# Who normalises the rows: ACT in place of DVE at four more places

## What was changed

The normalisation of ATTN and FFN_2 of both batches moves from DVE to ACT: 32 of DVE's 40 operations. DVE makes `minus_mean` = -mean * rstd for 4 tiles in one operation, and ACT computes rstd * x + minus_mean, one operation a tile. DVE keeps FFN_1 of batch 0. `minus_mean` and its semaphore now exist once for each batch.

```diff
@@ -246,7 +246,7 @@
         mean_var = sb("mean_var", [P, BATCH, TB, 2])
         var_eps = sb("var_eps", [P, BATCH, TB])
         rstd = sb("rstd", [P, BATCH, TB])
-        minus_mean = sb("minus_mean", [P, TB])
+        minus_mean = sb("minus_mean", [P, BATCH, TB])
         xn = sb("xn", [P, BATCH, TB, D])
         xn_t = sb("xn_t", [P, BATCH, TB, P])
 
@@ -326,7 +326,7 @@
             logits_ok shifted_ok expo_ok picked_ok rank_ok
             expert_ok rows_ok xt_tr xt_ok up_w_pad up1_ok up3_ok silu_ok hid_ok
             y_ok ysb_ok qkv_ok roped_ok v_ok qk_ok q_tr qt_ok kv_ok sums_mm
-            times_ok parts_mm den_ok past_ok state_ok attn_ok attn_tr attnt_ok proj_ok x_ok own_v own_x summed_ok out_st v_ones minus_ok""".split()
+            times_ok parts_mm den_ok past_ok state_ok attn_ok attn_tr attnt_ok proj_ok x_ok own_v own_x summed_ok out_st v_ones""".split()
         S = {n: sem(n) for n in names}
         xs_in = [sem(f"xs_in{i}") for i in range(RING)]
         w_in = [sem(f"w_in{i}") for i in range(W_RING)]
@@ -337,6 +337,7 @@
         stats_ok, aggr_ok, var_ok, rstd_ok, xn_ok, xnt_tr, xnt_ok = (
             [sem(f"{n}{b}") for b in range(BATCH)]
             for n in ("stats_ok", "aggr_ok", "var_ok", "rstd_ok", "xn_ok", "xnt_tr", "xnt_ok"))
+        minus_ok = [sem(f"minus_ok{b}") for b in range(BATCH)]
         y_back = [[sem(f"y_back{b}_{i}") for i in range(GROUPS)] for b in range(BATCH)]
 
         FFN_1, ATTN, FFN_2 = range(3)
@@ -726,12 +727,12 @@
 
         @block.scalar
         def _(act):
-            def normalise_1(h):
-
-                act.wait_ge(S["minus_ok"], h + 1)
+            def normalise(b, norm, h):
+
+                act.wait_ge(minus_ok[b], 2 * norm + h + 1 - (2 if b == 0 else 0))
                 for t in range(h * HALF, (h + 1) * HALF):
-                    act.activation(xn[:, 1, t, :], x_sb[:, 1, t, :], ACT.Identity, bias=minus_mean[:, t:t + 1],
-                                   scale=rstd[:, 1, t:t + 1]).then_inc(xn_ok[1], 1)
+                    act.activation(xn[:, b, t, :], x_sb[:, b, t, :], ACT.Identity, bias=minus_mean[:, b, t:t + 1],
+                                   scale=rstd[:, b, t:t + 1]).then_inc(xn_ok[b], 1)
 
             def copy_norm(b, norm, h):
                 act.wait_ge(xnt_tr[b], 2 * norm + h + 1)
@@ -807,6 +808,7 @@
 
             def stage(b, k):
                 if NORMALISE <= k < FIRST_CHUNK:
+                    normalise(b, ATTN, k - NORMALISE)
                     copy_norm(b, ATTN, k - NORMALISE)
                 elif k == FIRST_CHUNK:
                     values(b, 0)
@@ -825,6 +827,7 @@
                 elif k == LAST_CHUNK:
                     copy_attn(b, TB - 1)
                 elif k in (NORMALISE_2, NORMALISE_2B):
+                    normalise(b, FFN_2, int(k == NORMALISE_2B))
                     copy_norm(b, FFN_2, int(k == NORMALISE_2B))
 
             def route(s, step):
@@ -846,7 +849,7 @@
                 if what == "normalise":
                     b, h = args
                     if b == 1:
-                        normalise_1(h)
+                        normalise(b, FFN_1, h)
                     copy_norm(b, FFN_1, h)
                 elif what == "route":
                     route(*args)
@@ -875,12 +878,12 @@
                 dve.wait_ge(S["gate_tr"], 1)
                 nc.vector.tensor_copy(gate_t[:, :], LOGITS[:, 0:E]).then_inc(S["gate_ok"], 1)
 
-            def minus_means(h):
+            def minus_means(b, norm, h):
 
                 half = slice(h * HALF, (h + 1) * HALF)
-                dve.wait_ge(rstd_ok[1], h + 1)
-                nc.vector.scalar_tensor_tensor(minus_mean[:, half], mean_var[:, 1, half, 0], -1.0, rstd[:, 1, half],
-                                               ALU.mult, ALU.mult).then_inc(S["minus_ok"], 1)
+                dve.wait_ge(rstd_ok[b], 2 * norm + h + 1)
+                nc.vector.scalar_tensor_tensor(minus_mean[:, b, half], mean_var[:, b, half, 0], -1.0, rstd[:, b, half],
+                                               ALU.mult, ALU.mult).then_inc(minus_ok[b], 1)
 
             def tile_stats(b, norm, t):
                 nc.vector.bn_stats(stats[:, b, t, :], x_sb[:, b, t, :]).then_inc(stats_ok[b], 1)
@@ -1121,7 +1124,7 @@
                 if COMBINE <= k < NORMALISE:
                     combine(b, k - COMBINE)
                 elif NORMALISE <= k < FIRST_CHUNK:
-                    normalise(b, ATTN, k - NORMALISE)
+                    minus_means(b, ATTN, k - NORMALISE)
                 elif k == FIRST_CHUNK:
                     wait_from(dve, S["state_ok"], b * (TB + 1))
                     v.memset(state[:, 0, :], 0.0).then_inc(S["state_ok"], 1)
@@ -1148,7 +1151,7 @@
                         tile_aggr(b, FFN_2, t)
                     half_var(b, FFN_2, 1)
                 elif k in (NORMALISE_2, NORMALISE_2B):
-                    normalise(b, FFN_2, int(k == NORMALISE_2B))
+                    minus_means(b, FFN_2, int(k == NORMALISE_2B))
 
             for what, *args in order:
                 if what == "norm_stats":
@@ -1164,7 +1167,7 @@
                 elif what == "logits":
                     b, h = args
                     if b == 0:
-                        minus_means(h)
+                        minus_means(1, FFN_1, h)
                 elif what == "route":
                     s, step = args
                     (choose_a, choose_b, choose_c, place_a, place_b, place_c, place_d, place_e)[step](s)
```

## The computation

```python
def _layernorm(x, axis=-1, eps=1e-05):
    m = jnp.mean(x, axis=axis, keepdims=True)
    v = jnp.var(x, axis=axis, keepdims=True)
    return (x - m) / jnp.sqrt(v + eps)
...
x = x + 0.5 * _L0_ffn_ref(_layernorm(x, axis=-1), L0_ffn_gate_w, L0_ffn_expert_bias, L0_ffn_w1, L0_ffn_w2, L0_ffn_w3)
x = x + _L0_attn_ref(_layernorm(x, axis=-1), L0_attn_wq, L0_attn_wk, L0_attn_wv, L0_attn_wo)
x = x + 0.5 * _L0_ffn_ref(_layernorm(x, axis=-1), L0_ffn_gate_w, L0_ffn_expert_bias, L0_ffn_w1, L0_ffn_w2, L0_ffn_w3)
```

## The kernel as it stood

| | before |
|---|---|
| time, median of 3 runs | 394.5 us (391.35 to 395.32) |
| the profiled execution: time | 392.09 us |
| the profiled execution: span | 390.3 us |
| busy PE | 309.6 us (79%) |
| busy POOL | 241.7 us (62%) |
| busy DVE | 221.3 us (57%) |
| busy ACT | 147.8 us (38%) |
| chain that ended last | PE 35%, POOL 23%, DVE 13%, DMA 12%, issue 8%, ACT 7% |
| xn by DVE, L900 | 40 operations, 340 ns median |
| xn by ACT, L733 | 8 operations, 480 ns median |

### Its profile

The page is one execution under the profiler, slowest core; times in us unless marked ns, Lnnn a source line. Parts: engine busy times, 40 slices in busy tenths (PEclk is TensorE's granted clock), DMA queues, the critical chain, the costliest instruction groups (busy, mean ns, idle before and its releaser), DMA issues.

```text
span 390.3 us, 8183 instructions
## 1 busy us (share of the span) xinstructions
PE 309.6 (79%) x2281; PEld 278.1 (71%) x2281; DVE 221.3 (57%) x808; ACT 147.8 (38%) x435; POOL 241.7 (62%) x237
## 2 busy tenths in 40 slices
PE   2553999998967899997852888999887799998960
PEld 2443999998766788876741776888676699798850
DVE  6680684222183888886595559898838722431213
ACT  2452484544414323223560332323246554343420
POOL 3207577777786787782436377777755377777750
PEclk9999999999969999999995899999999999999995
DMA  8626678776572322233037432322233676976615
GB/s 212 130 107 186 192 241 257 224 223 196 160 238 86 103 65 89 66 95 96 18 126 244 146 97 60 93 66 89 86 118 108 211 231 206 303 203 202 204 51 168
DMA packets 44201, 58.52 MB, mean 150 GB/s; under 512 B 6776, under 2 KB 38016, under 8 KB 44160
## 3 DMA queue, kind: packets, MB, share of 16 engines
q1 hardware_dynamic: 37120, 41.75, 36.7%
q0 software_dynamic: 5888, 12.07, 9.8%
q10 hardware_dynamic: 1152, 4.19, 2.9%
HBM read 46.58 MB, written 11.40 MB: 149 GB/s over the span
## 4 chain that ended last, share of the span: by engine, by line
PE 35%; POOL 23%; DVE 13%; DMA 12%; issue 8%; ACT 7%; SPq 0%; ACTq 0%; POOLq 0%; DVEq 0%
PE bank L577 14%; POOL kv L471 8%; POOL xs L440 8%; PE bank L605 8%; DMA xs<-rows_scr,row_from 6%; POOL y_scr L448 6%; PE bank L637 5%; PE bank L522 2%; PE bank L589 2%; ACT rows L754 2%; DMA y_scr<-y_sb,row_i 2%; DVE at_lane L1003 2%; DMA back<-y_scr 2%; DVE xn L900 2%; DVE hid L1029 1%
## 5 line engine op out<-in xcount | busy, mean ns | idle before, releaser
L577 PE MATMUL bank<-xs_t,w_up 128*128 128x128 f32 x1104 | 148.7, 285 | 9.8 <-DVE hid L1029 6.0
L577 PEld LDWEIGHTS bank<-xs_t,w_up 128*128 128x128 f32 x1104 | 138.0, 199 | 18.0 <-DVE hid L1029 7.3
L448 POOL DMA_INDIRECT y_scr<-y_sb,row_i x92 | 91.5, 995 | 50.8 <-ACT y_sb L780 33.0
L440 POOL DMA_INDIRECT xs<-rows_scr,row_from x92 | 90.2, 980 | 50.8 <-issue 22.3
L1029 DVE TENSOR_TENSOR hid<-silu,bank 128x384 f32<-128x384 f32 x92 | 50.6, 550 | 93.9 <-PE bank L577 91.8
L605 PE MATMUL bank<-w_sb,hid 128*128 x552 | 79.2, 280 | 3.9 <-DVE own L1104 1.8
L605 PEld LDWEIGHTS bank<-w_sb,hid 128*128 128x128 f32 x552 | 69.4, 193 | 6.4 <-issue 5.1
L768 ACT ACTIVATE silu<-bank 128x384 f32<-128x384 f32 x92 | 45.2, 491 | 58.9 <-PE bank L577 56.3
L776 ACT ACTIVATE xs_t<-bank 128x128 f32<-128x128 f32 x92 | 25.4, 276 | 50.7 <-PE bank L589 50.7
L637 PE MATMUL bank<-kv,consts_sb 128*128 128x288 f32 x128 | 38.0, 419 | 6.3 <-POOL kv L471 5.7
L589 PE MATMUL bank<-consts_sb,xs 128*128 128x128 f32 x92 | 27.0, 294 | 18.9 <-DMA xs<-rows_scr,row_from 18.7
(11 more groups left out here) (103 smaller groups left out, 297.6 us busy)
## 6 DMA issues: line engine op xcount, KB each, us to landing
w_up<-in_L_ffn_w_dram SPq DMA_DIRECT2D x184, 176.0 KB
rows_scr<-rows ACTq DMA_DIRECT2D x8, 512.0 KB, 4.1
back<-y_scr SPq DMA_DIRECT2D x16, 256.0 KB, 4.3
xs<-rows_scr,row_from POOLq DMA_INDIRECT x92, 3.5
y_scr<-y_sb,row_i POOLq DMA_INDIRECT x92
x_sb<-in_L_attn_x_dram SPq DMA_DIRECT2D x4, 256.0 KB, 4.3
w_sb<-in_L_ffn_w_dram SPq DMA_DIRECT2D x2, 512.0 KB, 7.2
out_dram<-x_sb SPq DMA_DIRECT2D x8, 128.0 KB, 2.4
```

The costliest lines, as they stand in the source:

```text
L440: g.indirect_dma_start(xs[:, n % RING, :], None, rows_scr[b], bass.IndirectOffsetOnAxis(ap=row_from[:, b, j:j + 1], axis=0)).then_inc(xs_i ...
L448: g.indirect_dma_start(y_scr[b], bass.IndirectOffsetOnAxis(ap=row_i[:, b, j:j + 1], axis=0), y_sb[:, b, j, :], None).then_inc(y_out[b], 16)
L577: ins = pe.matmul(up_bank[:, c * P:(c + 1) * P], w_up[:, n % W_RING, w, c * P:(c + 1) * P], xs_t[:, n % XT_RING, :], start=True, stop=True)
```

## On the chip

The edit cost 3.3% of the run time.

The kernel after takes 408.05 us (median of 6 runs, 406.26 to 414.09), the kernel before beside it 394.51 us (391.35 to 397.16). The ratio is 1.033, with a 95% interval of 1.028 to 1.039: slower by 13.5 us. The execution of 414.09 us, more than 1.5% above the fastest of its kernel, is not in the ratio. The profiled execution of after took 407.6 us, with a span of 405.8 us.

A forecast was written before the change was run, and what follows sets the result against it. The prediction took the order of work on TensorE, whose queue waits for four rows' tiles of xn, as the bound. Added waits of 8.6 us less 1.1 us gave 394.5 + 7.5 = 402.0 us, range 397.5 to 405.0 us.

The forecast's parts named there:

- ACT normalises only after what stands before it in its queue: Attention and second FFN: ACT's queue order delays xn, as with the attention's second half waiting for the down projection's copy.
- The forecast was 2.3 us a batch: Attention, both halves: transposes of the second half start at about 120.6 us instead of 118.36, 2.3 us later.
- The second FFN, 2.0 us a batch: Second FFN, both halves: xn at 189.7 us, where transposes had started at 187.79; 2.0 us, of it 1.0 first half.
- The terms of these waits: Each normalisation: about 0.2 us for a bias operation on DVE, 0.45 us more for four tiles on ACT.
- The forecast's 1.55 us: Normalisation of four tiles on ACT: 1.55 us, against 1.04 to 1.11 us on DVE.
- Taking work off DVE brings little: DVE loses 1.1 us at eight places; its earlier product of silu helps little, as TensorE stands behind the same xn.
- The sum, 2 x (2.3 + 2.0) = 8.6 us: Two batches, attention 2.3 us and second FFN 2.0 us each: 8.6 us of added time.
- 1.1 us were taken off: Waits for POOL and the gathers behind it: some added time should vanish there, 1.1 us, leaving 7.5 us.
- The rival to the forecast: POOL's gathers and stores set the pace, TensorE's queue makes up lost time: 394.5 us; chance of within 1% was 0.20.

## Review

### Why the prediction was wrong

The main cause of the 13.5 us: TensorE stands before xn in its queue. ACT delivers xn later than DVE did at all four places (the attention and the second FFN of both batches), and behind the longer idle time TensorE's granted clock falls to 0.50 of full speed, 1.2 GHz, at which it stays for the next 3 to 10 us (from 115.1 to 124.6 us at the attention of batch 0, for about 3.3 us at its second FFN). The four places together take 32.4 us in the trace before, 50.2 us after, and 40.7 us when the kernel after was run with TensorE kept busy by idle transposes in its waits, which held the clock at 1.00 (2.4 GHz). So in this pair of traces 8.3 us are the lateness and 9.5 us the clock. In time, the run with TensorE kept busy was 5.6 us slower than the kernel before, where the change alone is 13.5 us slower: about 8 us, more than half of the loss, went with the clock.

The forecast was slower, 402.0 us with a range up to 405.0 us; 408.05 us were measured. Point by point:

- ACT normalises only after what stands before it in its queue, and that sets when xn comes. Right. In the attention the second half had to wait for ACT's copy of the down projection's result: ACT ends that copy and begins xn, and TensorE idles 1.99 us. The forecast was 2.3 us a batch (its own times, 120.6 against 118.36 us, give 2.2); with the clock held, the way from the first xn to the second half's transposes was 5.25 us against 2.96 before, 2.3 us more.
- The second FFN, 2.0 us a batch (its own times, 189.7 against 187.79 us, give 1.9). Right: 1.8 us in both batches with the clock held.
- The terms of these waits. The operation on DVE that makes the bias cost about 0.2 us, as estimated: 0.19 us from its start to the start of xn (113.11 to 113.30 us). Four tiles on ACT took 1.64 us in the timeline. The forecast's 1.55 us is the chain's figure, and for that same row of the kernel before the timeline has 1.63 us; the chain of after gives 1.54 to 1.66 us. One such operation takes 480 ns. The Trainium skill, ScalarE: Activation LUTs, section What ACT_TABLE_LOAD costs, gives 186 ns + 0.833 ns an element, and about 93 ns for each scale or bias that comes from a tile. An estimate from that page is 479 ns for xn with both, and 386 ns for the scaled copy of the rows, in which only the scale comes from a tile. The traces agree, with 480 and 391 ns.
- Taking work off DVE brings little. Right as far as is known: DVE was busy 8.2 us less, and no gain from it stands in the traces. That TensorE's transposes stood ahead of what DVE could deliver earlier is read from the order of the queue, not tested by itself.
- The sum, 2 x (2.3 + 2.0) = 8.6 us. This is the step that failed: it holds a term for every wait and none for what the waits do to the matmuls behind them. It left these at their durations in the trace of before, 1.50 us for twelve of w_up; they took 2.77 and 2.66 us. Measured in the traces, the waits are 8.3 us, and the missing term is 9.5 us. The profile of before had warned of it: behind an idle time of 3.5 us that ended at 110.2 us its clock was 0.50, and twelve matmuls of w_up took 2.67 us at 113 us. The Trainium skill, TensorE: Matmul & The Clock Gate, section What's actually happening, says that the throttled state is the default and that activity releases it. By that rule the matmuls behind a lengthened wait are to be priced again, and these rows agree.
- 1.1 us were taken off, for waits on POOL and the gathers in which some of the delay would vanish. Small, and not borne out by the traces of before and after: between the places they agree within 0.1 us, and behind the last one they take 99.7 and 99.3 us. With TensorE kept busy it was 96.9 us there; as the kernel before with a few such transposes also needed only 97.7 us, no run shows whether any delay vanished. The rival to the forecast, that POOL sets the pace beside TensorE and makes the delay up (394.5 us), falls with the measured time.

That it does not matter which engine is late was shown by the kernel before with DVE normalising the same tiles twice, so that it was about as late as ACT: 407.49 us, 13.2 us slower, with the same 2.77 us for the twelve matmuls. Such idle transposes bring little in the kernel before, whose waits are shorter: with a few of them it gained only 1.5 us. Moving only the attention's normalisation to ACT cost 10.9 us, only the second FFN's 7.4 us.

### What to carry to other kernels

Price a longer wait of TensorE twice: the wait, and the work behind it, which may run at half the clock; here the second was the larger (9.5 us against 8.3 in the traces). Before moving work to an engine with a lower busy share, look at what stands ahead of it in that engine's queue at that very place, not at the share: ACT at 38% was the later engine than DVE at 57%. Whether a loss is the clock's can be tested cheaply, with matmuls in the waits whose result is overwritten, and with the same in the kernel before as a control.

### What was not expected of the hardware

Short waits were enough. At the second FFN, between matmuls at full clock, one idle time of 0.9 us and one of 1.95 us were followed by twelve matmuls at 2.66 us. But the clock did not fall by the length of the wait alone. With only the second FFN's normalisation on ACT, the same pair of idle times (0.88 and 1.94 us) stood at batch 1's second FFN, and the clock stayed up:

```profile
291.13 0.63 PE L523 MATMUL bank<-consts_sb,xn 128*128 128x128 f32 x4 [1.94 <-ACT xn L734]
...
291.60 1.50 PE L578 MATMUL bank<-xs_t,w_up 128*128 128x128 f32 x12
```

And it fell where nothing was lengthened. With only the attention on ACT, the second FFN's normalisation stayed on DVE and the wait ahead of it was that of the kernel before (0.96 us in both), but the timeline shows:

```profile
184.82 0.63 PE L523 MATMUL bank<-consts_sb,xn 128*128 128x128 f32 x4 [0.96 <-DVE xn L902]
...
185.28 2.69 PE L578 MATMUL bank<-xs_t,w_up 128*128 128x128 f32 x12
```

The twelve took 1.50 us there in the kernel before. With only the second FFN on ACT the clock fell in the same way at batch 0's untouched attention (there 0.30 us of idle time in the kernel before):

```profile
118.90 1.06 PE L523 MATMUL bank<-consts_sb,xn 128*128 128x128 f32 x4 [0.31 <-DVE xn L902]
...
119.75 2.76 PE L578 MATMUL bank<-xs_t,w_up 128*128 128x128 f32 x12
```

So the kernel before stands close to such falls at these places, and kernels with the same waits there differ in whether they have them. Its own executions vary too: over 13 of them the mean granted clock lay between 0.940 and 0.964, with 395.61 us at 0.940 and 391.45 us at 0.964; the kernel after lay at 0.920 to 0.934 in its 6. That fits the two halves of the change, which by themselves lose 18.3 us together, more than the whole, at least in direction; how often each place falls was not measured, since each kernel was profiled once. What decides it, at equal waits, stays open.
